# A transformer block on eight cores: first stage reordered, two diagonal key blocks in one step, loads and stores moved in the experts

### Which function is being tuned?

```python
# one core: x is (2048, 1024)
xn = layernorm(x)
q, k, v = split(xn @ w_qkv.T)                       # 16 heads of 64
attn = softmax(where(causal, q @ k.T / 8, -1e30))
a = (attn @ v) @ w_out.T
logits = xn @ wr + br                               # 4 experts
topk_vals, topk_idx = top_k(logits, 2); gates = softmax(topk_vals)
y = gelu(xn @ w1[e] + b1[e]) @ w2[e] + b2[e]        # hidden size 4096
c = gelu(b1[e]) @ w2[e] + b2[e];  c_sum = sum of c over the experts
f = sum over the row's 2 experts of gate * (y - c + c_sum)
out = x + a + f
```

### Which lines change?

The first stage no longer broadcasts the router's rows on TensorE: a DMA reads them with a stride of zero over the partitions, after the loads of `x`. The bias columns `b1` are transposed at the end of the stage and the first Gelu moves to the experts. The statistics of the next piece are computed one turn ahead, their last product moves from GpSimd to ScalarE, and the normalised rows are written by GpSimd's queue with a semaphore for each of four buffers. Two Q/K pairs, four V groups and two row tiles of logits move from the first stage into the attention of the first head pair, and the second half of the values moves from pairs 0 to 3 to pairs 1 to 3. In attention the last two key blocks of each query tile (256 and 128 query columns) share one step. In the experts the first `gw` load is issued within `emit_h`, eight `dense` tiles stand in the `emit_h` of steps 6 and 7 and eight in the `emit_y` of step 6, where before all 16 stood in step 6, and the last output tile is computed, evicted and added to `y` in two halves of 512 columns.

```diff
@@ -255,14 +256,13 @@
...
-        if j == 0:
-            v_b1 = I("sync", "SX", lambda e: e.dma_start(
-                b1st[:].rearrange("r (k c) -> r k c", k=4),
-                b1_h.ap().rearrange("k (r c) -> r k c", r=32)), 16)
-            v_wr = I("sync", "SX", lambda e: e.dma_start(
-                wr_bc[0:1, :], wr_h.ap().rearrange("(a k) d -> a (k d)", a=1)), 16)
-            v_br = I("sync", "SWR", lambda e: e.dma_start(
-                br_bc[:], bass.AP(br_h, 0, [[0, 128], [1, 4]])), 16)
+    v_b1 = I("sync", "SX", lambda e: e.dma_start(
+        b1st[:].rearrange("r (k c) -> r k c", k=4),
+        b1_h.ap().rearrange("k (r c) -> r k c", r=32)), 16)
+    v_br = I("sync", "SWR", lambda e: e.dma_start(
+        br_bc[:], bass.AP(br_h, 0, [[0, 128], [1, 4]])), 16)
+    v_wr = I("sync", "SWRB", lambda e: e.dma_start(
+        wr_bc[:], bass.AP(wr_h, 0, [[0, 128], [1, 4096]])), 16)
...
@@ -317,31 +317,17 @@
...
-    W("tensor", "SX", v_b1)
-    v_tr = 0
-    for e_ in range(NE):
-        v_tr = I("tensor", "ST", lambda t, e_=e_: t.transpose(
-            P45[0:128, e_ * 32:(e_ + 1) * 32], b1st[0:32, e_ * 128:(e_ + 1) * 128], ident[0:32, 0:32]))
-    W("scalar", "ST", v_tr)
-    v_b1c = I("scalar", "SS", lambda s: s.activation(b1_sb[:], P45[:, 0:128], AF.Identity))
-
-    W("tensor", "SX", v_wr)
-    v_wb = {}
-    for c in range(8):
-        bank = (P45, P67)[c // 2 % 2][:, c % 2 * 512:(c % 2 + 1) * 512]
-        if c == 0:
-            W("tensor", "SS", v_b1c)
-        if c >= 4:
-            W("tensor", "SS", v_wb[c - 4])
-        v_t = I("tensor", "ST", lambda t, c=c, bank=bank: t.matmul(
-            bank, onesq[0:1, :], wr_bc[0:1, c * 512:(c + 1) * 512], start=True, stop=True))
+
+    def bias_columns():
+        W("tensor", "SX", v_b1)
+        v_t = 0
+        for e_ in range(NE):
+            v_t = I("tensor", "ST", lambda t, e_=e_: t.transpose(
+                P45[0:128, e_ * 32:(e_ + 1) * 32], b1st[0:32, e_ * 128:(e_ + 1) * 128], ident[0:32, 0:32]))
         W("scalar", "ST", v_t)
-        v_wb[c] = I("scalar", "SS", lambda s, c=c, bank=bank: s.activation(
-            wr_bc[:, c * 512:(c + 1) * 512], bank, AF.Identity))
-    W("scalar", "SS", v_b1c)
-    v_hf = I("scalar", "SS", lambda s: s.activation(hfake[:], b1_sb[:], AF.Gelu))
-
-    guard = [("SS", v_wb[6]), ("SS", v_wb[7])]
+        return I("scalar", "SS", lambda s: s.activation(b1_sb[:], P45[:, 0:128], AF.Identity))
...
@@ -419,8 +407,8 @@
             pass
 
     def logit(ts, k, half):
-        if (ts, k, half) == (0, 0, 0):
-            W("vector", "SS", v_wb[7])
+        if (ts, k, half) == (2, 0, 0):
+            W("vector", "SWRB", v_wr)
             W("vector", "SWR", C["SWR"])
             W("vector", "SG", v_c2)
         if half == 0:
@@ -454,26 +442,25 @@
...
-        v_r = I("scalar", "SS", lambda s: s.activation(
-            r_a[:, sl], std_a[:, sl], AF.Exp, scale=cm05[:, 0:1]))
-        W("gpsimd", "SS", v_r)
-        W("gpsimd", "SV", v_ng)
-        return I("gpsimd", "SG", lambda g: g.tensor_tensor(
-            nmr_a[:, sl], nmr_a[:, sl], r_a[:, sl], ALU.mult))
+        E("scalar", lambda s: s.activation(r_a[:, sl], std_a[:, sl], AF.Exp, scale=cm05[:, 0:1]))
+        W("scalar", "SV", v_ng)
+        E("scalar", lambda s: s.drain())
+        v_n = 0
+        for ts in (2 * j, 2 * j + 1):
+            v_n = I("scalar", "SS", lambda s, ts=ts: s.activation(
+                nmr_a[:, ts:ts + 1], nmr_a[:, ts:ts + 1], AF.Identity, scale=r_a[:, ts:ts + 1]))
+        return v_n
 
     def norm_rows(ts, v_nm):
-        W("scalar", "SG", v_nm)
+        W("scalar", "SS", v_nm)
         if ts >= 4:
             W("scalar", "ST", v_tr[ts - 4])
-            W("scalar", "SXN", 16 * (ts - 3))
+            W("scalar", f"SXN{ts % 4}", C[f"SXN{ts % 4}"])
         v_xn[ts] = I("scalar", "SS", lambda s: s.activation(
             xnb[ts % 4][:], xtile(ts), AF.Identity, bias=nmr_a[:, ts:ts + 1], scale=r_a[:, ts:ts + 1]))
-        W("sync", "SS", v_xn[ts])
-        if ts >= 1:
-            W("sync", "SXN", C["SXN"])
-        C["SXN"] += 16
-        E("sync", lambda e: e.dma_start(
-            xn_h.ap()[ts * 128:(ts + 1) * 128, :], xnb[ts % 4][:]).then_inc(sem["SXN"], 16))
+        W("gpsimd", "SS", v_xn[ts])
+        I("gpsimd", f"SXN{ts % 4}", lambda e: e.dma_start(
+            xn_h.ap()[ts * 128:(ts + 1) * 128, :], xnb[ts % 4][:]), 16)
...
@@ -499,11 +486,10 @@
...
-    first_logits = [(ts, k, half) for ts in (0, 1, 2, 3, 8) for k in range(NE) for half in range(2)]
-    for j in range(10):
-        if j < 8:
-            v_nm = norm_stats(j)
-        if 1 <= j <= 8:
+    first_logits = [(ts, k, half) for ts in (2, 3, 8) for k in range(NE) for half in range(2)]
+    v_nm = norm_stats(0)
+    for j in range(9):
+        if j >= 1:
             transpose_out(2 * j - 2)
             transpose_out(2 * j - 1)
...
@@ -511,48 +497,52 @@
...
-        if j >= 2:
+        if j < 7:
+            v_nm = norm_stats(j + 1)
+        for _ in range((0, 0, 0, 3, 4, 4, 4, 4, 1)[j]):
+            logit(*first_logits.pop(0))
+        if 2 <= j < 8:
             for ts in (2 * j - 4, 2 * j - 3):
                 run_all(v_group(0, ts, True))
-            if j % 2 == 1:
+            if j % 2 == 1 and j < 7:
                 run_all(qk_group(0, (j - 3) // 2, False))
                 run_all(qk_group(0, (j - 3) // 2, True))
         if j < 8:
             transpose_in(2 * j)
             transpose_in(2 * j + 1)
-        for _ in range((0, 0, 4, 5, 5, 5, 5, 5, 5, 6)[j]):
-            logit(*first_logits.pop(0))
-        if j == 5:
-            E("vector", lambda v: v.drain())
-            v_t01 = I("vector", "SV", lambda v: v.memset(cnt[:, 0:1], 0.0))
-            W("gpsimd", "SV", v_t01)
-            load_wv(1)
-
-
-    steps = [(hp, qt, kb) for hp in range(NPAIR) for qt in range(4) for kb in range(4 * qt + 4)]
+    v_b1c = bias_columns()
...
+    steps = [(hp, qt, kb) for hp in range(NPAIR) for qt in range(4) for kb in range(4 * qt + 3)]
...
-        return hp, qt, kb, 128 * jd, 512 - 128 * jd
+        blocks = [(kb, 128 * jd, 512 - 128 * jd, 0)]
+        if jd == 2:
+            blocks.append((kb + 1, 384, 128, 256))
+        return hp, qt, kb, blocks, blocks[-1][2] + blocks[-1][3]
...
@@ -564,19 +554,20 @@
...
-        for h in range(2):
-            fn = (lambda t, h=h: t.matmul(
-                sb[:, h * 512:h * 512 + n],
-                k_sb[hp % 2][h * 64:h * 64 + 64, kb * 128:(kb + 1) * 128],
-                q_sb[hp % 2][h * 64:h * 64 + 64, qt * 512 + qo:(qt + 1) * 512],
-                start=True, stop=True))
-            if h == 0:
-                E("tensor", fn)
-            else:
-                v_qk[i] = I("tensor", "ST", fn)
+        for kk, qo, m, o in blocks:
+            for h in range(2):
+                fn = (lambda t, h=h, kk=kk, qo=qo, m=m, o=o: t.matmul(
+                    sb[:, h * 512 + o:h * 512 + o + m],
+                    k_sb[hp % 2][h * 64:h * 64 + 64, kk * 128:(kk + 1) * 128],
+                    q_sb[hp % 2][h * 64:h * 64 + 64, qt * 512 + qo:(qt + 1) * 512],
+                    start=True, stop=True))
+                if h == 1 and kk == blocks[-1][0]:
+                    v_qk[i] = I("tensor", "ST", fn)
+                else:
+                    E("tensor", fn)
...
@@ -586,35 +577,38 @@
...
-            d = p_sb[i % 3][:].rearrange("p (h c) -> p h c", h=2)[:, :, 0:128]
-            m = bass.AP(tri_bf, 0, [[128, 128], [0, 2], [1, 128]])
+            nb = len(blocks)
+            d = bass.AP(p_sb[i % 3], 0, [[1024, 128], [512, 2], [256, nb], [1, 128]])
+            m = bass.AP(tri_bf, 0, [[128, 128], [0, 2], [0, nb], [1, 128]])
...
-        need(("v", half, kb))
-        W("tensor", *v_ev[(half, kb)])
-        st, sp = kb == 0, kb == 4 * qt + 3
+        for kk, qo, m, o in blocks:
+            need(("v", half, kk))
+            W("tensor", *v_ev[(half, kk)])
+        sp = kb == 4 * qt + 2
...
+            for kk, qo, m, o in blocks:
+                c = (kk * NPAIR + hp) * 192 + h * 64
+                fn = (lambda t, h=h, kk=kk, qo=qo, m=m, o=o, c=c: t.matmul(
+                    P45[:, h * 512 + qo:(h + 1) * 512], v_sb[:, c:c + 128],
+                    p[:, h * 512 + o:h * 512 + o + m], start=(kk == 0), stop=(kk == 4 * qt + 3)))
+                if h == 1 and kk == blocks[-1][0]:
+                    v_av[i] = I("tensor", "ST", fn)
+                else:
+                    E("tensor", fn)
         if sp:
-            u = usb[0 if hp < 4 else 1 if hp < NPAIR - 1 else 2]
+            u = usb[3 if hp == 0 and qt < 2 else 0 if hp < 4 else 1 if hp < NPAIR - 1 else 2]
...
@@ -658,10 +652,19 @@
...
-    for ts in (9, 10, 11, 12, 13, 14, 15, 6, 7, 4, 5):
+    dveq += [lambda a=a: logit(*a) for a in first_logits]
+    for ts in (0, 1, 9, 10, 11, 12, 13, 14, 15, 6, 7, 4, 5):
         for k in range(NE):
             for half in range(2):
                 dveq.append(lambda ts=ts, k=k, half=half: logit(ts, k, half))
```

(112 more changed lines are left out.)

9 lines of the change are left out of this document (1 added, 8 removed).

### What did one profiled run look like?

The page is one execution under the profiler, slowest core; times in us unless marked ns, Lnnn a source line. Parts: engine busy times, 40 slices in busy tenths (PEclk is TensorE's granted clock), DMA queues, the critical chain, the costliest instruction groups (busy, mean ns, idle before and its releaser), DMA issues.

```text
span 1696.6 us, 22095 instructions; the slowest of 8 cores (1675.2 to 1696.6 us)
## 1 busy us (share of the span) xinstructions
PE 1508.3 (89%) x7616; PEld 664.6 (39%) x7616; DVE 486.7 (29%) x879; ACT 637.6 (38%) x809; POOL 215.2 (13%) x233
## 2 busy tenths in 40 slices
PE   4778889877888889989997999998999999978996
PEld 2333223222322235534643444443434445534642
DVE  3675665677333321122022012011011022122011
ACT  3448788766789762300400310400401402300410
POOL 2001211000001000102013002112020022111012
PEclk9989999988999799989999999999999999999998
DMA  8140000030004667685978934997942987894424
GB/s 249 63 75 1 13 14 1 13 50 14 13 15 99 137 139 176 155 127 114 153 120 133 142 50 88 170 140 107 143 93 34 141 132 114 126 143 76 87 40 75
DMA packets 113627, 160.14 MB, mean 94 GB/s; under 512 B 41813, under 2 KB 74709, under 8 KB 113113
## 3 DMA queue, kind: packets, MB, share of 16 engines
q0 software_dynamic: 66096, 119.55, 45.7%
q1 hardware_dynamic: 47402, 38.91, 8.8%
HBM read 194.09 MB, written 38.80 MB: 137 GB/s over the span
## 4 chain that ended last, share of the span: by engine, by line
PE 74%; ACT 7%; DVE 6%; DMA 6%; issue 5%; DVEq 1%; ACTq 0%; POOL 0%; SPq 0%; POOLq 0%; another core or an unknown queue 0%
PE P L1101 27%; PE P L1281 24%; PE P L382 5%; PE P L607 5%; ACT p L585 4%; PE P L568 4%; DMA y<-dst 2%; PE P L1179 2%; DMA gw<-w 2%; PE P L398 2%; DVE usb L621 2%; PE P L892 1%; PE P L1162 1%; ACT rcp L629 1%; ACT rcp L628 1%
## 5 line engine op out<-in xcount | busy, mean ns | idle before, releaser
L1101 PE MATMUL P<-xg,w1b 128*128 128x363 bf16 (+2 forms) x2560 | 468.8, 345 | 18.2 <-issue 15.7
L1281 PE MATMUL P<-w2b,h_sb 128*128 128x512 bf16 (+1 forms) x2176 | 467.4, 383 | 17.7 <-DVE yacc L1297 9.8
L1112 ACT ACTIVATE h_sb<-P,b_sb 128x363 bf16<-128x363 f32 (+1 forms) x320 | 195.2, 613 | 587.5 <-PE P L1101 505.6
L585 ACT ACTIVATE p<-P,cneg,c 128x1024 bf16<-128x1024 f32 (+1 forms) x320 | 330.0, 1072 | 76.4 <-PE P L568 67.3
L1101 PEld LDWEIGHTS P<-xg,w1b 128*128 128x128 bf16 x2560 | 251.3, 98 | 236.4 <-issue 31.1
L1281 PEld LDWEIGHTS P<-w2b,h_sb 128*128 128x128 bf16 (+1 forms) x2176 | 207.1, 99 | 279.0 <-issue 42.7
L607 PE MATMUL P<-p,v_sb 128*128 128x512 bf16 (+3 forms) x640 | 180.2, 362 | 20.4 <-DVE p L591 13.1
L382 PE MATMUL P<-xn_fm,wp 128*128 128x512 bf16 x512 | 150.1, 393 | 12.8 <-ACT v_sb L409 6.3
L568 PE MATMUL P<-q,k 64*128 64x512 bf16 (+3 forms) x640 | 119.1, 368 | 44.6 <-ACT p L585 43.8
L1300 DVE SCALAR_TENSOR_TENSOR yacc<-P,gate_sb,yacc 128x1024 f32<-128x1024 f32 x32 | 41.1, 1284 | 407.1 <-PE P L1281 401.5
L1297 DVE TENSOR_SCALAR yacc<-P,gate_sb 128x1024 f32<-128x1024 f32 x32 | 41.1, 1284 | 329.8 <-PE P L1281 323.3
(11 more groups left out here) (163 smaller groups left out, 694.2 us busy)
## 6 DMA issues: line engine op xcount, KB each, us to landing
w1b<-w POOLq DMA_DIRECT2D x32, 1024.0 KB, 16.1
w2b<-w POOLq DMA_DIRECT2D x32, 1024.0 KB, 18.4
xt<-x SPq DMA_DIRECT2D x8, 1024.0 KB, 19.0
xr<-x SPq DMA_DIRECT2D x16, 512.0 KB, 4.3
y<-xr SPq DMA_DIRECT2D x16, 512.0 KB, 5.0
gw<-w POOLq DMA_DIRECT2D x8, 1024.0 KB
y<-dst POOLq DMA_DIRECT2D x16, 512.0 KB, 11.2
wp<-wqk POOLq DMA_DIRECT2D x8, 512.0 KB, 6.0
```

The costliest lines, as they stand in the source:

```text
L585: v_exp[i] = I("scalar", "SS", lambda s: s.activation(dst, src, AF.Exp, bias=cneg8[:, 0:1], scale=c0125[:, 0:1]))
L1101: fn = (lambda t, b=b, hc=hc, dc=dc, o=o, n=n, bank=bank: t.matmul(bank[:, 0:n], w1b[b][:, dc * 512 + (hc % 4) * 128:dc * 512 + (hc % 4 + ...
L1112: geluv[i] = I("scalar", "SS", lambda s, hc=hc, o=o, n=n, bank=bank, col=col: s.activation(h_sb[:, hc * PITCH + o:hc * PITCH + o + n], ban ...
L1281: fn = (lambda tt, b=b, k=k, off=off, rows=rows, r=r, half=half, pt=pt: tt.matmul(pt[r:r + rows, half * 512:(half + 1) * 512], h_sb[:, k * ...
```

### How fast was the old version?

| what | value |
|---|---|
| time, median of 3 runs (range) | 1701.55 us (1693.19 to 1892.82) |
| time of the profiled execution | 1698.15 us |
| its span on the slowest core, core 7 | 1696.6 us |
| spans of the eight cores | 1675.2 to 1696.6 us |
| busy: TensorE, ScalarE, VectorE, GpSimd | 89%, 38%, 29%, 13% of the span |
| first normalised tile starts (chain of waits) | 32.89 us |
| first exponential of attention on the chain | 117.94 us |
| TensorE busy from 150 to 200 us | 43.45 of 50 us |
| TensorE waits for `gw`, from 190 to 900 us | 8.1 us |
| first expert matmuls start | 618.75 us |
| eviction of an expert's output tile, `yacc` | 1.29 us |

### What was expected?

The prediction took TensorE, busy for 89% of the span, to bound the kernel. Savings of 12 (first stage), 11 (diagonal), 8 (`gw`), 14 (`dense`) and 3 us (end) sum to 48 from 1698, thus 1650 us; range 1622 to 1680 us.

### Faster or slower?

Faster: a run takes 2.7% less time than it did.

The changed kernel takes 1654.79 us (median of 4 runs, 1648.92 to 1691.71), the kernel before 1699.44 us with one more run of it (median of 4). The ratio is 0.9726 with a 95% interval of 0.9672 to 0.9779: 2.7% faster. (The rows ahead of the prediction are of core 7.)

A forecast was written before the change was run, and what follows sets the result against it.

The forecast's parts named there:

- `dense` tiles: Experts: with fewer of these tiles close together, TensorE's idle time at the accumulating store shrinks, saving 14 us.
- first stage, less what the deferred work adds to attention: Before attention: earlier first row tile and better loop overlap, less deferred TensorE work landing in attention, save about 12 us.
- diagonal step: Attention: 32 times, exponentials of 512 and 256 columns become one of 768, 348 ns less each, saving 11 us.
- `gw` load: Experts: the 8.1 us wait for gw goes, its load being issued ahead of the next weights, saving 8 us.
- tail: Kernel end: two half tiles save about half of the last 1.29 us eviction and some landing time, 3 us.
- The early start saves 21 us, of which 8 are lost to the router rows: First stage: first tile starts near 12 instead of 32.9 us; router rows landing at about 48 us cost some 8.
- -13 + 9 - 8, about -12: First stage and attention: earlier start saves 13 us, deferred work costs 9, better overlap of the early loop saves 8.
- better overlap of the early loop, -8: First stage: better overlap in its early loop saves another 8 us.
- The way to slower: Near 1720 us if the late broadcast stalls the first stage past 118 us and moved work lengthens attention's query tiles; chance 0.06.

### Why the prediction came out right, and where its sum was wrong

The forecast of 1650 us, with 1622 to 1680 us as its range, held the measured 1654.79 us (ratio to the kernel before 0.9726, interval 0.9672 to 0.9779). The sum behind it did not hold: two errors of some 10 us, the first stage forecast too small and the `dense` tiles too large, cancelled. That the time came within 5 us is luck.

The terms of the sum, in us saved, beside what the traces show (the diagonal step and what the deferred work adds to attention by undoing them, the rest before against after):

| term | forecast | core 3 | mean of the eight cores |
|---|---|---|---|
| first stage, less what the deferred work adds to attention | 12 | 24.2 | 21.1 |
| diagonal step | 11 | 6.7 | 8.5 |
| `gw` load | 8 | 9.9 | 9.0 |
| `dense` tiles | 14 | 0.5 | 3.5 |
| tail | 3 | 2.6 | 1.3 |

**Main cause.** The first stage ends 29.2 us earlier on core 3 (attention starts at 90.9 us instead of 120.1, of 43.5 us gained in the span), 26.6 us in the mean of the eight cores. Two parts of the change make this, and each was measured by undoing it. VectorE's schedule is the larger: with each turn's statistics behind the logits of the turn before again, 36 logits in the stage instead of 20 and the second half of the values loaded there (these were not tried apart), in a kernel otherwise changed and with the router rows broadcast by TensorE, attention started 17.3 us later (105.4 against 88.1; mean 14.6) and the time was 18 us longer (1672.37 against 1654.25 us). ScalarE's waits for the statistics rose with it from 3.2 to 29.4 us; the kernel before had 30.8 us of them. The deferral is the other: with four V groups and two Q/K pairs back in the first stage, attention started 14.1 us later (mean 12.5). 17.3 + 14.1 - 2.8, the last being what the broadcast by DMA costs, is 28.6 of the 29.2 us; in the means 14.6 + 12.5 - 1.4 is 25.7 of 26.6. These are effects of separate runs; no run undid both. Nor did one take the new place of the row stores or of the last product of the statistics by itself: on core 3 the chain before passed through four row stores from 34.7 to 49.1 us, but ScalarE waited only 1.2 us for them, and the sum leaves little for them.

**"The early start saves 21 us, of which 8 are lost to the router rows" was mis-sized.** All were lost. The first tile did start early (13.0 instead of 33.4 us), but the DMA of the router rows was issued at 25.6 us, behind the loads of `x`, and landed at 56 us, not 48. VectorE waited 19.4 us for it, and TensorE 14.2 us. In the changed kernel ScalarE therefore still waited 22.8 us for statistics, 15.0 us of it at once. With the broadcast back on TensorE, where it takes 14.0 us ahead of everything, the kernel took 1654.25 us: no difference. With the first logits two turns later, VectorE's wait fell to 0.6 us, attention started 10.1 us earlier (mean 13.6) and the kernel took 1639.5 us. So the mechanism was foreseen and its size was not. In the first 30 us the DMA engines were busy for 0.92 of the time, in the next 30 for 0.81. The Trainium skill says in "DMA: Bandwidth & Descriptors", section "Issuing engines are not separate DMA queues", that transfers of all issuing engines run on the same 16 DMA engines and interleave; the trace agrees, as from 25.6 to 56 us SyncE's transfers (6.4 MB, the 2 MB broadcast and about half of `x` among them) and GpSimd's (2.6 MB) moved side by side, and the broadcast took 30.4 us to land.

**"-13 + 9 - 8, about -12" for the first stage left a term out.** The 17.4 us of deferred work were charged to attention with half their size (+9), but never credited to the first stage, which gave up 14.1 us with them (mean 12.5). The charge was somewhat high: attention without the deferred work was 5.0 us shorter (mean 5.5). The third term, "better overlap of the early loop, -8", stands for VectorE's schedule, worth 17.3 us (mean 14.6). The rows for it were on the chain: in the turn from 82 to 91 us five logits of 0.75 us stand ahead of the statistics on which ScalarE, then TensorE, waits. The Trainium skill says in "Perfetto Trace Analysis", section "Optimization Strategy", that a kernel with several regimes, in which the most contended engine changes over time, may gain by interleaving them. The deferral moves work from one such stretch into another, and the trace agrees that this gains: 14.1 us out of one stage, 5.0 us into the next.

**The diagonal step: 11 us forecast, 6.7 us measured on core 3, 8.5 us in the mean.** The ScalarE time saved is as computed (two steps took 776 + 562 ns, the shared one 992), but the forecast took all of it off the time. Why some is lost is not shown; it fits that TensorE is busy for 428.2 of attention's 497.2 us and ScalarE for 381.1, so that ScalarE does not set the pace everywhere. Attention as a whole kept its 497 us on core 3 because the deferred work and the saved step nearly cancel (5.0 against 6.7 us).

**The `gw` load was right:** 8 us forecast. `emit_y` of the first step went from 77.9 to 68.0 us (7.1 to 10.4 us less on the eight cores), and to 80.2 us in a kernel with the experts as before. The wait of 8.3 us went, and the granted clock in that stretch, 0.93 with the idle time in it, was 1.00.

**The spread `dense` tiles: 14 us forecast, 0.5 us measured on core 3** (-2.7 in one step, +2.2 in another) **and 3.5 us in the mean of the cores.** The step that failed took the idle time of one window of one core for the kernel's. Of the 14.4 us idle in it, 9.9 us were the wait for the store and 4.4 us waits for evictions into `yacc`, which the change leaves. And only core 7 (9.9 us), core 0 (8.2 us) and core 6 (2.3 us) had the wait; on core 3 the stage took 67.3 us before and after. On the slowest core the forecast was near: on core 7 the same stage went from 81.5 to 70.8 us. But which core is slowest, and which has the wait, changes from run to run, so what these tiles are worth in the time is not known by itself; no run undid them alone. With all three edits of the experts undone the kernel took 1672.53 us, 18 us more, where the three forecast terms add up to 25 us.

**The tail: 3 us forecast, 2.6 us measured on core 3** behind the last expert matmul (16.7 to 14.1 us), 0.3 to 2.6 us on the eight cores.

**The way to slower** (the broadcast landing so late that the first stage passes its old 118 us) had the right mechanism: the wait came, and took the early start, but no more.

### What carries over to other kernels?

In a software-pipelined stage, look at what stands ahead of the instruction on which the next engine waits: work that nobody needs soon (here the logits) belongs behind the statistics that start the next turn, and that was worth 17.3 us here (order and number of the logits together), while freeing TensorE of a broadcast was worth nothing. An input that is loaded behind everything else must not be read early by an engine with other duties; putting off its first reader by two turns turned a useless early start into 10 to 16 us, depending on the core. When work is moved from one stage to another, write down both sides, what the first stage gives up and what the second can hide, and check on several cores that a wait is there before pricing its removal.

### What was not expected of the hardware?

Issuing the eight loads of `x` in a row held SyncE's queue until 19 us, one issue alone 8.78 us and the next 5.70 us, and issuing the 2 KB load of `br` took another 5.93 us. So the DMAs written ninth to eleventh in the program were issued at 19.1, 19.7 and 25.6 us, though the trace shows no wait of SyncE before them. The zero-stride read of 16 KB into all 128 partitions (2 MB) then took 30.4 us from issue to landing, beside the 14.0 us of TensorE that it replaced.
